# One of a graph layer's three matrix products, z, taken as seven block products after Strassen in groups 1 to 15

### What is the reference?

```python
def layer(x, adj, weight, wq, wk):           # x 128 x 64 x 512 float32, adj 128 x 64 x 64, weights 512 x 512
    output = jnp.einsum('bni,io->bno', x, weight)
    q = jnp.einsum('bni,io->bno', x, wq)
    k = jnp.einsum('bni,io->bno', x, wk)
    alpha = jnp.einsum('bno,bmo->bnm', q, k)
    alpha = jnp.maximum(alpha, 0.0) * (adj != 0).astype(alpha.dtype)
    alpha = jax.nn.softmax(alpha, axis=1)
    return jnp.einsum('bnm,bmo->bno', alpha, output)
out = layernorm(x + layer(x, adj, weight, wq, wk))   # over the last axis, eps 1e-5
```

### What does the change do?

For groups 1 to 15, m and the turned x are taken as 2 x 2 blocks of 256 x 256, and z's four blocks come from seven block products: 84 matmuls of 256 columns instead of 48 of 512. Before them, VectorE makes four sums of x's blocks per group (`add_t`) and, once, four sums of m's blocks (`add_m`); ScalarE and GpSimd split the sums of x. Three partial results are kept in SBUF (`keep`) and added to others by VectorE (`add_up`). Group 0's z stays as it was, and its first step also makes the sums. x of the next group but one is asked for a group ahead, and is turned in v's stage, which is where VectorE's step now begins. The buffer y goes: the residual is added into x's own rows. The diff is cut to its core; empty lines are left out.

```diff
@@ -138,7 +152,32 @@
         FIRST_TILES = (1, 2, 3, 0)
-        WK_SLOTS = (1, 2, 3, 1)
+        Z_ORDER = (2, 1, 5, 6, 7, 4, 3)
+        A11, A21, A12, A22 = range(4)
+        LEFT = {1: A11, 2: A12, 4: A22, 5: 4, 6: 5, 7: 6, 3: 7}
+        RIGHT_SUM = {5: 0, 6: 1, 7: 2, 4: 3}
+        Z_BANK = {1: 0, 6: 0, 7: 0, 4: 0, 2: 1, 5: 2, 3: 2}
+        V_BANK = (1, 0, 2, 3)
+        FIRST_V_BANK = (0, 1, 2, 3)
+        def z_place(k, g):
+            return 7 * (g - 1) + Z_ORDER.index(k) + 1
+        def z_block(s, J, n):
+            return zT[:, J * H:(J + 1) * H, s, n * W:(n + 1) * W]
+        def two_rows(flat):
+            return flat.rearrange("p (j n) -> p j n", n=W)
         FIRST_UNITS = ((1, 0), (1, 1), (2, 0), (2, 1), (3, 0), (3, 1), (1, 2), (2, 2), (3, 2), (1, 3), (2, 3), (3, 3))
         TURN_WQ_AFTER = (3, 2)
...
@@ -193,6 +232,24 @@
                 for q in range(C):
                     sp.dma_start(dst[q * Q:(q + 1) * Q], src[q]).then_inc(loaded, 16)
+            def load_turned(g):
+                if g == 0:
+                    sp.wait_ge(tile_turned, R)
+                else:
+                    sp.wait_ge(turned, halves_before(g) + 2)
+                load_quads(x_quads[:], x_cols[g + 1], x_quads_loaded)
+            def load_rows(g):
+                slot = g % 2
+                sp.wait_ge(stored[slot], 16 * (g // 2 + 1))
+                sp.dma_start(x_sb[:, slot], x_rows[g]).then_inc(x_loaded[slot], 16)
+            def store(g):
+                sp.wait_ge(normalised, R * (g + 1))
+                sp.dma_start(out_rows[g], x_sb[:, g % 2]).then_inc(stored[g % 2], 16)
             for slot in range(2):
                 sp.sem_inc(stored[slot], 16)
...
+            sp.wait_ge(w_low_pool, C - H)
+            load_rows(1)
+            sp.wait_ge(wq_turned, C)
+            load_rows(0)
+            load_turned(1)
+            load_turned(2)
+            for g in range(G - 1):
+                if g + 3 < G - 1:
+                    load_turned(g + 3)
+                store(g)
+                if g + 2 < G:
+                    load_rows(g + 2)
             for r in range(R):
                 if r < END:
                     sp.wait_ge(normalised, R * (G - 1) + r + 1)
                 else:
                     sp.wait_ge(normalised_end, 1)
...
-                split_product(product[r][:], lambda c, s: xT[:, slot, c, s, r * P:(r + 1) * P],
+            def right(k, slot, kk, t):
+                if k in RIGHT_SUM:
+                    return t_split[:, RIGHT_SUM[k], kk, t, :]
+                c = kk if k == 1 else H + kk
+                n = 1 if k == 3 else 0
+                return xT[:, slot, c, t, n * W:(n + 1) * W]
+            def z_product(g, slot, k):
+                if k in RIGHT_SUM:
+                    pe.wait_ge(t_low, 4 * (g - 1) + RIGHT_SUM[k] + 1)
+                for j in range(H):
+                    mm = split_product(product[Z_BANK[k]][:, j * W:(j + 1) * W],
+                                       lambda c, s: m_split[:, LEFT[k], c, s, j * P:(j + 1) * P],
+                                       lambda c, s: right(k, slot, c, s), chunks=range(H), starts=k in (1, 2, 5) and j == 0,
+                                       last=H - 1, goes_on=True)
+                mm.then_inc(z_done, 1)
+            def v_tile(slot, r, banks=V_BANK):
+                split_product(product[banks[r]][:], lambda c, s: xT[:, slot, c, s, r * P:(r + 1) * P],
                               lambda c, s: w_split[:, c, s, :]).then_inc(v_ready, 1)
-            def logits_of(g, slot):
-                pe.wait_ge(z_low, C * g + C)
+            def logits_of(g, slot, first=False):
                 for r in range(R):
+                    if first and r == 0:
+                        pe.wait_ge(first_z_low, C)
+                        pe.wait_ge(m_kept, H)
+                    elif not first and r % H == 0:
+                        pe.wait_ge(z_low, 2 * (g - 1) + r // H + 1)
+                        pe.wait_ge(z_low_pool, 2 * (g - 1) + r // H + 1)
                     rows = slice(r * P, (r + 1) * P)
                     for c in range(C):
                         nc.tensor.matmul(raw_logits[:, r], zT[:, c, HIGH, rows], xT[:, slot, c, :, rows],
...
+            def first_step():
+                for i in range(C):
+                    if i > 0:
+                        pe.wait_ge(v_low, i)
+                    for c in range(C):
+                        if i == 0:
+                            pe.wait_ge(m_low, c + 1)
+                        mm = split_product(product[i][:], lambda c, s: first_left(c, i, s),
+                                           lambda c, s: xT[:, 0, c, s, :], chunks=[c])
+                    mm.then_inc(first_z_ready, 1)
+                pe.wait_ge(first_z_low, 1)
+                v_tile(0, 0, FIRST_V_BANK)
+                logits_of(0, 0, first=True)
+                pe.wait_ge(v_low, R)
+                pe.wait_ge(m_sums_low, H)
             def step(g, half, slot, first=False, last=False):
-                if not first:
-                    pe.wait_ge(turned_low, halves_before(g) + 2)
-                for i in range(C):
-                    if not first:
-                        pe.wait_ge(v_low, R * g - R + i + 1)
-                    elif i > 0:
-                        pe.wait_ge(v_low, i)
-                    if first and i == 0:
-                        for c in range(C):
-                            pe.wait_ge(m_low, c + 1)
-                            mm = split_product(product[0][:], lambda c, s: m_split[:, c, s, 0:P],
-                                               lambda c, s: xT[:, 0, c, s, :], chunks=[c])
-                        mm.then_inc(z_ready, 1)
-                    else:
-                        z_chunk(slot, i)
-                    if not first and i in (1, 2):
-                        attend(g - 1, 2 * i - 2)
-                        attend(g - 1, 2 * i - 1)
+                if first:
+                    first_step()
+                    return
+                pe.wait_ge(turned_low, halves_before(g) + 2)
+                pe.wait_ge(v_low, R * g - R + 1)
+                z_product(g, slot, 2)
+                pe.wait_ge(v_low, R * g - R + 2)
+                z_product(g, slot, 1)
+                pe.wait_ge(v_low, R * g - R + 3)
+                z_product(g, slot, 5)
+                pe.wait_ge(z_kept, 3 * (g - 1) + 1)
+                z_product(g, slot, 6)
+                for r in (0, 1):
+                    attend(g - 1, r)
+                pe.wait_ge(z_kept, 3 * (g - 1) + 2)
+                z_product(g, slot, 7)
+                for r in (2, 3):
+                    attend(g - 1, r)
+                pe.wait_ge(z_kept, 3 * (g - 1) + 3)
+                z_product(g, slot, 4)
+                pe.wait_ge(z_added, 3 * (g - 1) + 2)
+                z_product(g, slot, 3)
                 if last:
                     end_of(g, slot)
                     return
-                for r in range(1 if first else R):
-                    pe.wait_ge(z_low, C * g + r + 1)
-                    v_tile(slot, r)
-                    if r == 0:
-                        logits_of(g, slot)
-                if first:
-                    pe.wait_ge(v_low, R)
+                pe.wait_ge(z_added, 3 * (g - 1) + 1)
+                v_tile(slot, 0)
+                logits_of(g, slot)
+                v_tile(slot, 1)
+                v_tile(slot, 2)
+                v_tile(slot, 3)
...
+            def keep(g, i, k):
+                act.wait_ge(z_done, z_place(k, g))
+                nc.scalar.copy(parts[:, i], product[0][:]).then_inc(z_kept, 1)
+            def added_part(g, i, J, n):
+                act.wait_ge(z_added, 3 * (g - 1) + i + 1)
+                nc.scalar.copy(z_block(HIGH, J, n), two_rows(parts[:, 3 + i])).then_inc(z_high, 1)
+            def z21_part(g):
+                act.wait_ge(z_done, z_place(4, g))
+                nc.scalar.copy(z_block(HIGH, 1, 0), two_rows(product[0][:])).then_inc(z_high, 1)
...
+            def t_part(g, i):
+                act.wait_ge(t_added, 4 * (g - 1) + i + 1)
+                nc.scalar.copy(t_split[:, i, :, HIGH, :], t_raw[:, i]).then_inc(t_high, 1)
...
             def step(g, half, slot, first=False, last=False):
-                if not first:
+                def turn_part(h):
+                    turn_high(halves_before(g + 1) + h, h, h, xT[:, 1 - slot])
+                def t_parts(tiles):
+                    for i in tiles:
+                        t_part(g + 1, i)
+                if first:
+                    first_z_part(0)
+                    m_sums_part(0)
+                    first_z_part(1)
+                    turn_part(0)
+                    first_z_part(2)
+                    m_sums_part(1)
+                    first_z_part(3)
+                    turn_part(1)
+                    v_part(g, FIRST_TILES[3], 3)
+                    t_parts(range(4))
+                else:
                     act.wait_ge(logits_ready, g)
```

(246 more changed lines are left out.)

112 lines of the change are left out of this document (50 added, 62 removed).

### Where does the old version spend its time?

How to read it: one execution, slowest core, us unless ns; L and a number is a source line. 1 busy time by engine, 2 the same in 40 slices (tenths; PEclk the granted TensorE clock), 3 DMA queues, 4 the chain that set the end, 5 groups by cost and what they waited for, 6 DMA issues and landing times.

```text
span 482.9 us, 6645 instructions
## 1 busy us (share of the span) xinstructions
PE 472.2 (98%) x2335; PEld 399.3 (83%) x2335; DVE 300.9 (62%) x572; ACT 182.1 (38%) x291; POOL 104.6 (22%) x116
## 2 busy tenths in 40 slices
PE   7999999999999999999999999999999999999994
PEld 5888788888888888888888888888888888888884
DVE  4665856657565665756567575656757565675656
ACT  4433343333433334343433434343343434334142
POOL 1103230503113050311305031130503113050013
PEclk9999999999999999999999999999999999999998
DMA  9997119081451808145190814609082450905022
GB/s 208 229 182 189 64 50 213 0 221 41 124 137 50 211 0 192 69 125 135 38 222 0 204 57 116 145 37 223 0 185 76 118 143 25 235 0 174 0 89 87
DMA packets 70873, 55.70 MB, mean 115 GB/s; under 512 B 18640, under 2 KB 53456, under 8 KB 70864
## 3 DMA queue, kind: packets, MB, share of 16 engines
q1 hardware_dynamic: 70416, 55.19, 45.6%
q10 hardware_dynamic: 448, 0.39, 0.3%
HBM read 38.80 MB, written 16.78 MB: 115 GB/s over the span
## 4 chain that ended last, share of the span: by engine, by line
PE 94%; DVE 2%; DMA 1%; ACT 1%; SPq 1%; issue 1%; POOL 0%; POOLq 0%; DVEq 0%; ACTq 0%
PE product L250 70%; PE raw_logits L269 9%; PE attended L303 9%; PE raw_logits L271 3%; PE raw_logits L250 1%; PE attended L250 1%; DMA x_quads<-in_x 1%; SPq L159 0%; DVE zT L529 0%; PE attended L288 0%; SPq L163 0%; DVE blocks L647 0%; DVE logits L616 0%; DVE halfT L517 0%; DVE zT L551 0%
## 5 line engine op out<-in xcount | busy, mean ns | idle before, releaser
L250 PE MATMUL product<-w_split,xT 128*128 128x512 f32 (+1 forms) x780 | 182.1, 388 | 1.7 <-DVE xT L524 1.4
L250 PE MATMUL product<-xT,m_split 128*128 128x512 f32 x768 | 181.7, 389 | 0.0
L250 PEld LDWEIGHTS product<-w_split,xT 128*128 128x128 f32 x780 | 143.7, 188 | 31.7 <-DVE xT L524 1.8
L250 PEld LDWEIGHTS product<-xT,m_split 128*128 128x128 f32 x768 | 144.1, 188 | 29.9
L775 POOL TENSOR_TENSOR xT<-halfT,xT 128x1024 fp32r<-128x1024 f32 x30 | 72.1, 2405 | 301.4 <-ACT xT L400 301.4
L551 DVE TENSOR_TENSOR v<-product,v 128x512 fp32r<-128x512 f32 x63 | 43.4, 689 | 89.6 <-ACT v L428 89.1
L424 ACT CAST zT<-product 128x512 fp32r<-128x512 f32 x64 | 37.6, 589 | 134.2 <-PE product L250 134.1
L551 DVE TENSOR_TENSOR zT<-product,zT 128x512 fp32r<-128x512 f32 x64 | 43.6, 681 | 59.0 <-ACT zT L424 58.9
L435 ACT ACTIVATE y<-y,shift,rstd 128x512 f32<-128x512 f32 x63 | 46.5, 805 | 47.1 <-POOL shift L793 47.1
L428 ACT CAST v<-product 128x512 fp32r<-128x512 f32 x63 | 36.7, 584 | 67.3 <-PE product L250 67.3
L269 PE MATMUL raw_logits<-xT,zT 128*128 128x256 f32 x256 | 60.1, 332 | 0.1
(11 more groups left out here) (64 smaller groups left out, 183.0 us busy)
## 6 DMA issues: line engine op xcount, KB each, us to landing
x_sb<-in_x SPq DMA_DIRECT2D x16, 1024.0 KB, 8.7
x_quads<-in_x SPq DMA_DIRECT2D x60, 256.0 KB, 6.3
out<-y SPq DMA_DIRECT2D x15, 1024.0 KB, 5.4
adj_sb<-in_adj SPq DMA_DIRECT2D x8, 256.0 KB, 4.4
y<-in_L_gnn_wk SPq DMA_DIRECT2D x16, 64.0 KB, 4.2
y<-in_L_gnn_wq SPq DMA_DIRECT2D x2, 512.0 KB, 5.1
out<-y SPq DMA_DIRECT2D x4, 256.0 KB, 2.0
x_sb<-in_L_gnn_weight SPq DMA_DIRECT2D x6, 128.0 KB, 4.4
```

Source lines behind the costliest of these rows:

```text
L250: mm = nc.tensor.matmul(bank, stationary(c, s), moving(c, t), start=(c == 0 and s == t), stop=(c == C - 1 and s == LOW))
```

### How long did it take before?

| | before |
|---|---|
| median of three runs | 485.16 us (484.71 to 485.29) |
| profiled execution: its own time, its span | 484.91 us, 482.9 us |
| TensorE busy, matmuls | 472.2 us (98%), 2335 |
| VectorE busy | 300.9 us (62%) |
| ScalarE busy | 182.1 us (38%) |
| GpSimd busy | 104.6 us (22%) |
| z's matmuls, busy | 181.7 us, 768 of 512 columns |
| v's matmuls, busy | 182.1 us, 780 |
| chain that ended last | 94% TensorE |
| ScalarE's copy of one bank of z, 128 x 512 | 589 ns, 64 times |
| VectorE's low part of one bank of z | 681 ns, 64 times |
| busy in one group, 229.5 to 259.0 us (a little over one period) | TensorE 29.50, VectorE 18.88, ScalarE 11.56, GpSimd 6.79 us |

### What happened to the run time?

Change in run time: +10.3%.

The kernel after takes 535.52 us (median; 532.31 to 535.81) against 485.01 us in the same comparison, a ratio of 1.103 (95% interval 1.098 to 1.107). The profiled execution of it has a span of 533.9 us against 482.9 us, 51.0 us more.

The account below looks back on a forecast made before the run. TensorE, busy for 98% of the span, was taken to set the time. 485.2 - 12 (z) + 1.5 (waits) + 5.4 (group 1) + 1 (group 0's sums, loads) = 481.1 us, taken as 480.5, range 475.5 to 485.0.

Parts of the forecast that it names:

- The gain per group: z of a group: 84 products at 0.12 us, 10.08 us instead of 10.88, 0.80 us less; 12 us over 15 groups.
- in the steady groups I find each operand ready before its product: Steady groups: TensorE hardly waits for copies and sums; 0.1 us a group counted for waits, 1.5 us in all.
- the one with the least slack in the sum: Steady groups: the tightest operand is product 1's copy ahead of product 6, with 0.8 us to spare.
- The rival named in the prediction: Copies and sums late in every group, TensorE waiting 1 us in each of 15: about 490 us; slower given 0.08.
- The first groups: Start and group 1: 5.4 us more idle before product 6, about 1 us for group 0's sums and reordered loads.

### Why was the prediction wrong?

The main cause: in each of the 13 groups 2 to 14, VectorE's sums of the blocks of x, which read both inputs from SBUF, stood still while GpSimd ran its subtractions of x, and what stood behind them reached TensorE as a hole of 2.3 us. The sums took 2.77 and 2.88 us where the same instruction takes 0.68 us with GpSimd idle. Three runs show it, each without touching the sums: with GpSimd's subtractions of x cut to an eighth of their columns the kernel took 487.6 us, with the same work in four pieces 487.9 us (one execution each), and with the same instructions started later 491.9 us, against 535.5 us. In all three the steady period fell from 30.05 or 31.41 us to 27.5 us. The Trainium skill's page "SBUF — State Buffer", section "Who interferes with whom", states this: a VectorE instruction with two SBUF inputs contends with a GpSimd instruction that reads SBUF, and the one that comes second is blocked for the other's whole instruction. The traces agree: a sum begun at 251.59 ended at 254.36, 0.55 us behind the end of GpSimd's first subtraction (251.38 to 253.81), and with pieces of a quarter it took 1.11 us, again ending 0.55 us behind the piece.

Point by point:

- **The gain per group: right.** z of a group takes 84 matmuls of 256 columns instead of 48 of 512. The prediction took 0.120 us a matmul of 256 columns, from two half-width runs at the end, and so 0.8 us less a group. Measured: 0.120 us, and periods of 27.50 us instead of 28.24 where nothing waits, 0.74 us less. Half the columns is not half the time: 0.120 us against 0.227.
- **The step that failed: "in the steady groups I find each operand ready before its product", with 0.1 us a group for waits.** The hole is 2.29 us. The prediction priced the four sums at 0.68 us each, the price of a VectorE instruction that reads PSUM and SBUF, and put GpSimd's 2.4 us subtractions beside them as if the engines were independent. The change puts ScalarE's high parts at the start of z's stage, and so GpSimd's subtractions on the very stretch of the sums. The first three sums took about 6.2 us instead of 2.1, and the adding up behind them started 7.65 us into the step (257.09 less 249.44), against 3.69 with GpSimd's subtractions cut to an eighth, or started later. The product whose copy is late was also not the one with the least slack in the sum (product 1's, for product 6), but product 6's, for product 7: ScalarE works in order, and had the copy of the late added block in front. With product 6's copy put ahead of that one, and nothing else changed, the kernel took 511.5 us: a wait of 1.50 us was left at another place, so the order is part of the cost and the slow sums are behind all of it.
- **What it cost: 2.55 us a group** (30.05 less 27.50), 33.1 us in 13 groups, where 1.5 us was forecast for all. The rival named in the prediction, 1 us of waiting in every group and about 490 us, had the right kind of loss, late chains, at well under half of its size, and not what made them late.
- **The clock was no term at all.** In 7 of the 13 groups, every second one in the main, the granted clock was 0.50, the level of 1.2 GHz, about from the end of the hole: product 7 took 2.72 us instead of 1.5 (in the first of the seven the clock fell only within it). Those periods are 31.41 us instead of 30.05, and together cost 9.6 us. With the hole gone, or with 1.50 us of wait in its place, the steady part shows no lowered clock. So 33.1 us of waits plus 9.6 us of clock less 9.6 us of gain (13 times 0.74) is the 33.1 us that the 13 periods added.
- **The first groups: foreseen, too small.** The prediction put 6.4 us on the start and group 1. Measured: 17.0 us between v of group 0 and v of group 1. It did see that the copy for product 6 waits behind the high parts of x, and put 5.4 us on it; the wait was 2.7 us, since TensorE itself came late. It did not see VectorE waiting 4.1 us for adj ahead of the sums of m (with 2.5 us of TensorE's ahead of the logits), VectorE's list of group 0 running 4.0 us past TensorE's (its wait ahead of group 1's z; GpSimd held VectorE there too: two of its four sums of x took 2.26 and 1.76 us), the hole ahead of product 7 in group 1 (3.55 us), nor half clock behind two of these holes (24 products in 5.2 us instead of 2.9; 12 in 2.7 instead of 1.4, and the attention behind them). Moving the wait for adj back alone gave 531.5 us, 4 us less.
- **What is left.** Without the hole in the steady groups the change still doesn't win: 487.9 us (with GpSimd's work in four pieces) against 484.8. The 14 periods with a gain of 0.74 us bring 10.4 us, and the stretch to group 1's v costs 12.7 us (33.5 instead of 20.8), with 1.1 us at the end. Bringing the start's list forward met GpSimd's work again: with product 1's copy ahead of the high parts of x and the wait for adj at the first mask the kernel took 490.3 us, and TensorE's waits in group 1 were still 4.4 and 7.15 us. Whether an order of the start exists that avoids this is open; pieces on GpSimd and the later wait for adj were not run together.

### What carries over to other kernels?

Before work is moved to engines with room in their busy share, list which of VectorE's instructions read both inputs from SBUF, and lay them against GpSimd's instructions in the same stretch: each that overlaps can cost up to a whole GpSimd instruction (here 2.1 us of 2.4), and the profile books it as busy time of VectorE, not as a wait. If they can't be kept apart, cut GpSimd's instructions into short ones: here that alone turned 535.5 into 487.9 us. And a gain of some per cent on the engine that bounds a kernel needs every chain around it to have slack for its worst place, since here the hole cost 2.55 us a group, more than three times the 0.74 us gained, and at times the clock besides.

### What did the runs show of the hardware?

- A VectorE sum with two SBUF inputs, 128 x 512 float32: 0.68 us alone, 2.77 and 2.88 us behind GpSimd subtractions of 2.44 and 2.84 us, 1.11 and 1.23 us behind pieces of a quarter; in all four cases it ended 0.55 us behind the GpSimd instruction. Additions of VectorE with one input in PSUM weren't lengthened: 0.69 us at 235.06 in the kernel after, inside a GpSimd subtraction (234.72 to 236.01).
- An instruction with a single input is hit too: VectorE's compare of adj, 128 x 256 from SBUF, took 0.28 us alone and 2.50 us when GpSimd had started 0.08 us before it. The Trainium skill's page "SBUF — State Buffer", section "Who interferes with whom", names this kind of instruction (tensor_scalar) among those that can contend with GpSimd; the 2.50 us agree.
- GpSimd pays as well: its subtraction took 2.63 us in the mean in the kernel after, 2.41 us before the change. Of a pair in a steady group the first, which came ahead of the sum, took 2.44 us, and the second, which came while the sum was under way, 2.84 us. Pieces cost more: the two subtractions took 5.24 us together, and 7.11 us as eight pieces. The line of the kernel before:

```profile
L775 POOL TENSOR_TENSOR xT<-halfT,xT 128x1024 fp32r<-128x1024 f32 x30 | 72.1, 2405 | 301.4 <-ACT xT L400 301.4
```

- A wait of 2.3 us ahead of product 7 was followed by half clock in 7 of 13 otherwise equal groups, over product 7 and the first matmuls behind it. A wait of 1.5 us in 13 equal groups was followed by it in none.
